# Attention scores from two float32r parts instead of three bfloat16 parts, with even and odd heads in two halves of the array's rows

**Profiler page.** How to read it: one execution, slowest core, us unless ns; L and a number is a source line. 1 busy time by engine, 2 the same in 40 slices (tenths; PEclk the granted TensorE clock), 3 DMA queues, 4 the chain that set the end, 5 groups by cost and what they waited for, 6 DMA issues and landing times. The chain is left out here.

```text
span 1139.6 us, 21424 instructions
## 1 busy us (share of the span) xinstructions
PE 1040.6 (91%) x7511; PEld 484.9 (43%) x7511; DVE 954.1 (84%) x2227; ACT 721.1 (63%) x1357; POOL 288.8 (25%) x323
## 2 busy tenths in 40 slices
PE   4597999999999999999999999999998899999990
PEld 3312334333333333333333333333333677777770
DVE  8896888989898899889999889999943777777873
ACT  3704777677677767767766776776677556666660
POOL 4746760020020011002002000200200354444442
PEclk9957999999999999999999999999999999999995
DMA  4576761220111122032012202200222568666646
GB/s 119 150 235 201 257 205 64 78 67 2 59 68 47 30 82 62 2 105 49 20 29 92 53 22 84 66 2 1 98 68 98 161 199 292 222 220 214 215 129 237
DMA packets 74118, 125.46 MB, mean 110 GB/s; under 512 B 18835, under 2 KB 46299, under 8 KB 70939
## 3 DMA queue, kind: packets, MB, share of 16 engines
q1 hardware_dynamic: 62091, 93.62, 26.2%
q0 software_dynamic: 10368, 29.24, 7.4%
q10 hardware_dynamic: 1552, 1.23, 0.3%
HBM read 72.30 MB, written 50.76 MB: 108 GB/s over the span
## 5 line engine op out<-in xcount | busy, mean ns | idle before, releaser
L921 DVE TENSOR_REDUCE blockmax<-bank 128x1 f32<-128x512 f32 x1024 | 647.1, 682 | 71.0 <-PE bank L653 71.0
L829 ACT ACTIVATE probs<-bank 128x512 f32<-128x512 f32 x1024 | 537.2, 602 | 263.5 <-PE bank L670 262.5
L653 PE MATMUL bank<-k_st,q_st 96*128 96x512 bf16 x1024 | 401.9, 393 | 21.2 <-DVE blockmax L921 15.9
L670 PE MATMUL bank<-q_st,k_st 99*128 99x512 bf16 x1024 | 388.2, 383 | 11.0 <-DMA q_st<-m_parts 8.0
L685 PE MATMUL bank<-probs,vh 128*17 128x256 f32 x4096 | 270.9, 382 | 3.4 <-ACT probs L829 1.0
L670 PEld LDWEIGHTS bank<-q_st,k_st 99*128 99x128 bf16 x1024 | 99.8, 98 | 196.9 <-ACT probs L829 90.9
L653 PEld LDWEIGHTS bank<-k_st,q_st 96*128 96x128 bf16 x1024 | 100.2, 98 | 181.9 <-DVE blockmax L921 123.9
L685 PEld LDWEIGHTS bank<-probs,vh 128*17 128x17 f32 x4096 | 94.3, 96 | 138.4 <-ACT probs L829 68.1
L1314 POOL DMA_INDIRECT y_scratch<-y_row,to_row x92 | 99.7, 1084 | 127.9 <-DVE y_row L1214 101.4
L1295 POOL TENSOR_TENSOR x_res<-att,x_in 128x512 f32<-128x512 f32 x8 | 10.2, 1272 | 440.8 <-DVE att L974 440.8
L1304 POOL DMA_INDIRECT sorted_scratch<-x_row,slot_i x64 | 62.9, 983 | 162.5 <-DVE slot_i L1064 145.1
(11 more groups left out here) (177 smaller groups left out, 757.6 us busy)
## 6 DMA issues: line engine op xcount, KB each, us to landing
w_sb<-w_scratch SPq DMA_DIRECT2D x23, 1024.0 KB, 6.7
sorted_scratch<-blank SPq DMA_DIRECT2D x8, 2112.0 KB, 7.2
w_scratch<-w_hl POOLq DMA_DIRECT2D x24, 512.0 KB, 3.8
w_sb<-w_scratch SPq DMA_DIRECT2D x23, 512.0 KB, 3.7
w_raw<-in_L_ffn_W_dram POOLq DMA_DIRECT2D x24, 256.0 KB, 6.2
q_st<-m_parts SPq DMA_DIRECT2D x384, 0.5 KB
x_sb<-sorted_scratch SPq DMA_DIRECT2D x23, 264.0 KB, 3.6
final<-y_scratch SPq DMA_DIRECT2D x6, 512.0 KB, 7.8
```

The costliest lines, as they stand in the source:

```text
L653: nc.tensor.matmul(ps_m[s % 3][:], q_st[0:ROWS, h % STACKS, q:q + P], k_st[0:ROWS, h % STACKS, 512 * j:512 * j + 512], start=True, stop=Tr ...
L670: nc.tensor.matmul(ps_s[s % 3][:], k_st[0:ROWS + 3, h % STACKS, P * t:P * t + P], q_st[0:ROWS + 3, h % STACKS, q:q + 512], start=True, sto ...
L829: nc.scalar.activation(probs[:, g % PROBS, j, :], ps_s[s % 3][:], ACT.Exp).then_inc(probs_done, 1)
L921: vec.tensor_reduce(blockmax[:, u % 2, c, j:j + 1], ps_m[s % 3][:], AX.X, ALU.max).then_inc(max_done, 1)
```

**Old kernel.**

| what | before |
|---|---|
| median of 3 runs | 1146.13 us |
| profiled execution: time, span | 1141.38 us, 1139.6 us |
| TensorE matmul busy | 1040.6 us (91%) |
| VectorE busy | 954.1 us (84%) |
| ScalarE busy | 721.1 us (63%) |
| GpSimd busy | 288.8 us (25%) |
| reduces of maxima L921 | 1024, 647.1 us busy, 71.0 us idle before them |
| exponentials L829 | 1024, 537.2 us busy, 263.5 us idle before them |

**Reference program.**

```python
x = x + attn(layernorm(x))          # x: (2, 2048, 128) float32
x = x + moe(layernorm(x))           # 8 experts, top 2, hidden 512

def attn(x):                        # H = 8 heads, dk = 16, values of width 128 per head
    xn = (x - mu) * rsqrt(var + eps) * gamma + beta
    q, k, v = heads(xn @ Wq + bq), heads(xn @ Wk + bk), heads(xn @ Wv + bv)
    scores = einsum('bhsd,bhtd->bhst', q, k) / sqrt(dk)
    att = einsum('bhst,bhtd->bhsd', softmax(scores), v)
    return att.reshape(S, B, D, H).sum(axis=-1).reshape(B, S, D)
```

**Patch.** Queries and keys are kept in two float32r parts. Three products of parts remain, so a stack has 48 rows, and two rows subtract the maximum. Even heads lie in partitions 0 to 63 and odd heads in 64 to 127, and the matmuls name that half by `tile_position`; four stacks fit. In the set-up VectorE no longer normalises nor fills the rows of ones (GpSimd normalises, DMAs write the ones), and it makes the two low parts straight from PSUM. GpSimd also normalises in the routing, whose later steps move by two. The buffers of the end lie in tiles that are free by then.

```diff
-PRODUCTS = ((0, 0), (0, 1), (0, 2), (1, 0), (1, 1), (2, 0))
+PRODUCTS = ((0, 0), (0, 1), (1, 0))
 ROWS = DK * len(PRODUCTS)
-STACKS = 3
+MROWS = 2
+HALF = P // 2
+STACKS = 4
+def stack_rows(h, first, count):
+    base = HALF * (h % 2) + first
+    return slice(base, base + count), h // 2 % 2
...
-            nc.tensor.matmul(ps_m[s % 3][:], q_st[0:ROWS, h % STACKS, q:q + P],
-                             k_st[0:ROWS, h % STACKS, 512 * j:512 * j + 512], start=True, stop=True
-                             ).then_inc(max_ps, 1)
+            rows, buf = stack_rows(h, 0, ROWS)
+            nc.tensor.matmul(ps_m[s % 3][:], q_st[rows, buf, q:q + P], k_st[rows, buf, 512 * j:512 * j + 512],
+                             start=True, stop=True, tile_position=(HALF * (h % 2), 0)).then_inc(max_ps, 1)
...
-            nc.tensor.matmul(ps_s[s % 3][:], k_st[0:ROWS + 3, h % STACKS, P * t:P * t + P],
-                             q_st[0:ROWS + 3, h % STACKS, q:q + 512], start=True, stop=True
-                             ).then_inc(score_ps, 1)
+            rows, buf = stack_rows(h, 0, ROWS + MROWS)
+            nc.tensor.matmul(ps_s[s % 3][:], k_st[rows, buf, P * t:P * t + P], q_st[rows, buf, q:q + 512],
+                             start=True, stop=True, tile_position=(HALF * (h % 2), 0)).then_inc(score_ps, 1)
...
-        nc.vector.memset(k_st[ROWS:ROWS + 3, :, :], 1.0)
...
-        def normalise(g):                     # VectorE
-            dve.wait_ge(rstd_done, g + 1)
+        def normalise(g):                     # GpSimd
+            pool.wait_ge(mv_done, g + 1)
+            pool.wait_ge(rstd_done, g + 1)
             for j in range(4 * g, 4 * g + 4):
...
-        def query_out(g): ...                 # with query_rest, query_part3 on VectorE, key_rest, key_part3 on GpSimd
+        def query_low(g):
+            b, c = g // 4, 512 * (g % 4)
+            dve.wait_ge(qh_done, g + 1)
+            nc.vector.scalar_tensor_tensor(out=part[0][1][:, b, c:c + 512], in0=ps_q[g % 2][:], scalar=bq_s[:],
+                                           in1=part[0][0][:, b, c:c + 512].bitcast(F32), op0=ALU.add,
+                                           op1=ALU.subtract).then_inc(ql_done, 1)
+        def key_low(g): ...                   # the same for keys
...
-            if step == 4:
-                vec.tensor_copy(m_parts[:, par, 1, :], negmax_r[:]).then_inc(m2_done, 1)
-            if step == 5:
-                tt(m_parts[:, par, 2, :], negmax_r[:], m_parts[:, par, 1, :], ALU.subtract).then_inc(m_ready, 1)
```

More of the change, by code:

```diff
@@ L36 @@
 PAIR_STEPS = 4 * UNIT
-TAIL = 64
+TAIL = 66
 HC = HID // P
@@ L50 @@
 ROUTE_STEPS = 24
-STACK_SEM = 16 * 2 * 3
-DIRECT_SEM = 16 * 2 * 6
-MROW_SEM = 16 * 3 * 4
+STACK_SEM = 16 * 2 * 2
+DIRECT_SEM = 16 * 2 * 3
+MROW_SEM = 16 * MROWS * 4
 def in_groups(step, g):
@@ L59, in in_groups, with load_stack, place_stack @@
         step(g)
[L62 to L74, removed]
-    for n, (i, j) in enumerate(PRODUCTS):
-        rows = slice(DK * n, DK * n + DK)
-        sp.dma_start(q_st[rows, buf, :], part[0][i][heads, b, :]).then_inc(landed[buf], 16)
-        sp.dma_start(k_st[rows, buf, :], part[1][j][heads, b, :]).then_inc(landed[buf], 16)
+def stack_rows(h, first, count):
+    base = HALF * (h % 2) + first
+    return slice(base, base + count), h // 2 % 2
+def load_stack(sp, parts_d, q_st, k_st, h, landed):
+    for dst, first, src in ((q_st, 0, parts_d[0, h, 0:1].to_broadcast([2, DK, SEQ])),
+                            (q_st, 2 * DK, parts_d[0, h, 1:2]),
+                            (k_st, 0, parts_d[1, h, 0:2]),
+                            (k_st, 2 * DK, parts_d[1, h, 0:1])):
+        rows, buf = stack_rows(h, first, 2 * DK if first == 0 else DK)
+        sp.dma_start(dst[rows, buf, :].bitcast(F32), src).then_inc(landed[h % STACKS], 16)
+def place_stack(sp, part, q_st, k_st, h, landed):
+    b, heads = h // HEADS, slice(DK * (h % HEADS), DK * (h % HEADS) + DK)
+    for n, (i, j) in enumerate(PRODUCTS):
+        rows, buf = stack_rows(h, DK * n, DK)
+        sp.dma_start(q_st[rows, buf, :].bitcast(F32), part[0][i][heads, b, :].bitcast(F32)
+                     ).then_inc(landed[h % STACKS], 16)
+        sp.dma_start(k_st[rows, buf, :].bitcast(F32), part[1][j][heads, b, :].bitcast(F32)
+                     ).then_inc(landed[h % STACKS], 16)
 def setup_programs(nc, ctx, io, parts_d, keep, stacks, vh, bank):
@@ L110, in setup_programs @@
     rstd = sb("rstd", [P, TILES])
-    part = [[sb(f"part{w}{i}", [P, BATCH, SEQ], BF16) for i in range(3)] for w in "qk"]
-    qf, kf = sb("qf", [P, 2, 512]), sb("kf", [P, 2, 512])
-    qr, kr = sb("qr", [P, 2, 512]), sb("kr", [P, 2, 512])
+    part = [[sb(f"part{w}{i}", [P, BATCH, SEQ], F32R) for i in range(2)] for w in "qk"]
+    wq_s, bq_s = sb("wq_s", [P, D]), sb("bq_s", [P, 1])
+    one_rows = sb("one_rows", [KEYB, P])
     ps_t, ps_q, ps_k, ps_v = (bank[3], bank[4]), (bank[0], bank[1]), (bank[2], bank[6]), (bank[5], bank[7])
@@ L121, in setup_programs @@
     q_ps, k_ps, v_ps = sem("q_ps"), sem("k_ps"), sem("v_ps")
-    qf_done, q1_done, qr_done, q2_done, q3_done = [sem(f"{n}_done") for n in ("qf", "q1", "qr", "q2", "q3")]
-    kf_done, k1_done, kr_done, k2_done, k3_done = [sem(f"{n}_done") for n in ("kf", "k1", "kr", "k2", "k3")]
+    qh_done, ql_done, kh_done, kl_done = [sem(f"{n}_done") for n in ("qh", "ql", "kh", "kl")]
+    scaled, one_set = sem("wq_scaled"), sem("one_set")
     v_done, vh_one, ident_zero, ident_done, const_zero, const_done, iota_done, const_out = [
@@ L137, in setup_sync @@
             sp.dma_start(xs[:, 4 * g:4 * g + 4, :], x_t[:, 4 * g:4 * g + 4, :]).then_inc(x_landed[g], 16)
+        sp.wait_ge(one_set, 1)
+        for h in range(STACKS):
+            for i in range(MROWS):
+                rows, buf = stack_rows(h, ROWS + i, 1)
+                sp.dma_start(k_st[rows, buf, :].bitcast(F32).rearrange("a (c s) -> a c s", s=P), one_rows[:]
+                             ).then_inc(ones_landed, 16)
         for b in range(BATCH):
@@ L144, in setup_sync @@
                 if b == 0 and first == 3:
-                    sp.wait_ge(q3_done, done)
-                    sp.wait_ge(k3_done, done)
+                    sp.wait_ge(ql_done, done)
+                    sp.wait_ge(kl_done, done)
                     place_stack(sp, part, q_st, k_st, 0, stack_landed)
-                for i, (sq, sk) in enumerate(((q1_done, k1_done), (q2_done, k2_done), (q3_done, k3_done))):
+                for i, (sq, sk) in enumerate(((qh_done, kh_done), (ql_done, kl_done))):
                     for w, part_done in ((0, sq), (1, sk)):
                         sp.wait_ge(part_done, done)
-                        sp.dma_start(parts_d[w, heads, i, :, cols], part[w][i][:, b, cols]
+                        sp.dma_start(parts_d[w, heads, i, :, cols], part[w][i][:, b, cols].bitcast(F32)
                                      ).then_inc(parts_written[b], 16)
     def setup_gpsimd(pool):
+        nc.gpsimd.memset(one_rows[:], 1.0).then_inc(one_set, 1)
         nc.gpsimd.memset(ident[:], 0.0).then_inc(ident_zero, 1)
@@ L166, in rsqrt @@
                                     exponent[:, 0:4], ALU.pow).then_inc(rstd_done, 1)
[L168 to L179, removed]
+        def normalise(g):
+            pool.wait_ge(mv_done, g + 1)
+            pool.wait_ge(rstd_done, g + 1)
+            for j in range(4 * g, 4 * g + 4):
+                last = nc.gpsimd.tensor_scalar(xs[:, j, :], xs[:, j, :], mv[:, j, 0:1], rstd[:, j:j + 1],
+                                               ALU.subtract, ALU.mult)
+            last.then_inc(xhat_done, 1)
         def constants():
@@ L208, in constants @@
                            ).then_inc(iota_done, 1)
[L210 to L215, removed]
+        for g in range(GROUPS):
+            rsqrt(g)
+            normalise(g)
+        constants()
     def setup_scalar(act):
@@ L235, in norm_out, with query_high, key_high @@
                                  bias=beta_c[:], scale=gamma_c[:]).then_inc(xt_done, 1)
-        def key_out(g):
-            act.wait_ge(k_ps, g + 1)
[L239 to L256, removed]
+        def query_high(g):
+            b, c = g // 4, 512 * (g % 4)
+            act.wait_ge(q_ps, g + 1)
+            nc.scalar.activation(part[0][0][:, b, c:c + 512], ps_q[g % 2][:], ACT.Identity,
+                                 bias=bq_s[:]).then_inc(qh_done, 1)
+        def key_high(g):
+            b, c = g // 4, 512 * (g % 4)
+            act.wait_ge(k_ps, g + 1)
+            nc.scalar.activation(part[1][0][:, b, c:c + 512], ps_k[g % 2][:], ACT.Identity,
+                                 bias=bk_c[:]).then_inc(kh_done, 1)
+        act.wait_ge(qkw_landed, 32)
+        nc.scalar.activation(wq_s[:], wq[:], ACT.Copy, scale=float(DK) ** -0.5).then_inc(scaled, 1)
+        nc.scalar.activation(bq_s[:], bq_c[:], ACT.Copy, scale=float(DK) ** -0.5).then_inc(scaled, 1)
+        act.wait_ge(scaled, 2)
         for i in range(-3, GROUPS + 1):
-            in_groups(key_out, i - 1)
```

(120 more changed lines are left out.)

63 lines of the change are left out of this document (28 added, 35 removed).

**Effect.** The kernel now needs 2.2% more time.

The changed kernel takes 1170.34 us (median of 4 runs, 1166.96 to 1173.44) against 1144.88 us before in the same comparison: ratio 1.0217, 95% interval 1.0173 to 1.0262. The profiled execution took 1166.96 us, its span is 1164.3 us (1139.6 before).

A forecast was written before the change was run, and what follows sets the result against it. TensorE's order was taken to pace the main stage, VectorE close behind and setting the pace after overlap. From 1146 us, 52 us (main stage) and 15 us (set-up) came off: 1079 us, 8 in 10 between 1052 and 1125 us.

The forecast's parts named there:

- 52 us were to come from the main stage: Main stage: scores of one head and maxima of the next run side by side, closing VectorE's gaps; counted as 52 us.
- The set-up term (15 us): Set-up: VectorE is the busy engine; normalising (9.1 us) and the fill of ones (5.2 us) leave it; counted as 15 us.
- the halves overlap: Main stage: if they do, TensorE needs about 0.9 + 1.06 us per four steps.
- VectorE's 2.48 us: Main stage: VectorE's work per four steps, said to set the pace once scores and maxima overlap, against 2.83 us before.
- a turn through ScalarE: Main stage: score, two exponentials and next value product after each value product, nearly as long; one reason for counting only 52 us.
- the fifth of the steps: Main stage: with a lead of 52 of 64 steps, overlap holds for about four fifths; the other fifth gains nothing.
- The strongest way to the other side: A TensorE that waits more loses its clock; value products double to 2.1 us per four steps, about 1300 us; slower 0.05.
- the prediction's own 1.96 us: Main stage: TensorE's need per four steps if scores and maxima overlap, given as about 0.9 + 1.06 us.
- 1125 us: Whole kernel: time if the two halves do not overlap and the set-up alone is gained; also the range's upper end.

**Why the kernel became slower, and where the prediction failed.**

The kernel went from 1144.88 us to 1170.34 us, where 1079 us had been predicted: 52 us were to come from the main stage and 15 us from the set-up. Neither came: the scores began 17.8 us later, and the time from the first to the last exponential grew by 10.3 us. Against the forecast the main stage is the larger miss (62 us, the start 33 us); against the kernel before, the start is the larger loss.

**Main cause: the scores start 17.8 us later, because transfers crowd the DMA engines just when the first row maxima have to be written.** The first exponential moved from 96.0 to 113.8 us; the whole span grew by 24.7 us. In the changed kernel GpSimd is done with its set-up earlier and starts the experts' weights at 45 us instead of 56 us, among the stores of the parts, which are now float32 (two parts of 4 bytes an element instead of three of 2 bytes, a third more). TensorE waited 29.6 us for the maxima's transfers. With the weights held until these had landed, the first exponential came at 92.1 us and the time fell to 1149.76 us; with the weights started at 58 us, at 100.4 us and 1157.59 us; with the maxima's transfers on ScalarE's queue, at 100.5 us and 1157.44 us. All three point to contention and queue order, not to the engines' set-up work. So 13.4 of the 17.8 us belong to the weights' earlier start. The 4.4 us that are left may be the larger parts' own; no run isolates them.

**The set-up term (15 us) had the wrong path.** The prediction took VectorE as what bounds the set-up and counted the normalising and the fill of ones that leave it. VectorE did come to the first reduce 4.9 us earlier (at 52.2 us instead of 57.1 us). But what ended last before the first score was a DMA, with a wait that the trace of before already showed (7.2 us in which the first scores waited for the maxima's transfers). Taking work off the compute engines did nothing for these transfers, and with its new work GpSimd came to the experts' weights earlier, which then competed with them.

**The main stage: the halves overlap, as predicted, but the pace after that was mis-sized.** The prediction said that VectorE's 2.48 us would then set the pace of four steps, with some loss, and counted 52 us. The time between first and last exponential rose from 774.5 to 784.7 us instead. A score and a maximum do start together, and TensorE's busy time fell from 1040.6 to 1017.6 us; but a round of four steps only went from 2.84 to 2.72 us. Scores and maxima have three banks each, and TensorE takes its work in order: three of each go out after the value products of a round, the fourth waits for the first exponential and the first reduce, and the next value products stand behind it. The chain is exponential 0.60, hand-over and the maximum beside it 0.18, until the value products begin 0.42, value products 0.99, until the next exponential begins 0.53: 2.72 us, and as much by way of the reduces. The Trainium skill, "TensorEngine Tiling (Array Packing)", section "Key Properties", says that changing the tiling mode drains TensorE, where two tiles of one mode work independently. The trace agrees with the second part: matmuls in the two halves start together (484.06 us). For the first part, from the last maximum to the value products in column tiles pass 0.42 us, against 0.31 us before the change, where they began at 483.87 us behind this maximum; which part of either is a drain no run here separates.

```profile
483.56 0.38 PE L653 MATMUL bank<-k_st,q_st 96*128 96x512 bf16 x1
```

The prediction did see a turn through ScalarE that was "nearly as long" and took it for the wait of the value products on their probabilities. That was wrong in kind: issued one step later, the value products left the round at 2.73 us. Issued in two halves, eight instructions after every second step instead of sixteen after every fourth, they let it fall to 2.44 us, VectorE reduced without gaps, and the time fell by 22 us to 1148.29 us. So the limit of the overlapping rounds is the ring of three banks with the long value products in it; the number of banks itself was not varied.

**The steps in one half: counted as no gain, they are a loss.** The prediction set the fifth of the steps in which scores and maxima are of the same head at no gain, with 0.216 us for a float32r matmul, taken from the experts' stage. One after the other a float32r matmul of 48 or 50 rows in such a half begins every 0.235 us, against 0.22 us before, and a round takes 3.06 us against 2.84 us. With the maxima 64 steps ahead, where no step has both in one half, a head without routing took 44.2 us instead of 45.4 us, and the kernel 1153.39 us. Before the change a head took 45.5 us: of the 1.3 us that could be had, these rounds take back 1.2 us.

**The clock.** The strongest way to the other side was named as a TensorE that loses its clock in the whole main stage, for about 1300 us. (The sum is too low: the prediction's own 1.96 us, doubled for each of 256 rounds of 2.83 us, gives about 1400 us. Likewise 1146 less the 15 us of the set-up is 1131 us, not 1125 us.) That did not happen: it was granted 1.00 from 150 to 600 us. The first head did pay. TensorE was idle for 29.6 us up to 113 us; its clock was 0.50 (1.2 GHz, the lower of its two levels) and stayed so until about 135 us, although from 115 us on its matmuls filled the time. Before the change it rose at about 100 us, some 5 us after the first scores. The first head took 53.2 us instead of 48.5 us, which is 4.7 of the 10.3 us by which the main stage grew. The late start alone does not explain this: with the maxima 64 steps ahead instead of 52 the scores began later still, at 117.8 us, and the first head took 45.5 us at a mean clock of 0.93. Why the clock rose so late is open. Later it fell for a time in single heads with routing: one took 54.4 us at 0.94, where others took 52.2 us at 1.00. With the maxima 64 steps ahead three such heads took 53.5 to 57.2 us at 0.82 to 0.90, two others 50.4 us at 1.00, so that the clock took back part of what that change gained.

What is not settled: the three changes that gained most (weights later, maxima 64 steps ahead, value products in halves) were not tried together, so it is not shown that their gains (20.6, 17 and 22 us) add up. None of them alone made the kernel faster than before: the best, value products in halves, came out level with it (ratio 0.9994).

**What to carry to other kernels.**

Before counting what a faster engine gains, follow the ring of buffers. With three banks and TensorE working in order, the fourth block after the value products waited here for the first consumer, and the loop (consumer, hand-over, long piece, first block) set the pace at 2.72 us although the matmuls inside it overlapped; cutting the long piece in two gave 2.44 us. Where a set-up ends in a DMA, as here, work taken off an engine may only bring other traffic forward: look which small transfer the next stage waits for, and keep bulk traffic that nobody needs yet behind it. Where two things run side by side only if they lie in different places, make that so in every step; here twelve steps in 64 undid most of the gain of the others.

**What was not expected of the hardware.**

GpSimd took 793 ns to normalise a 128x128 tile with a mean and a scale for each partition (346 ns on VectorE before), while it splits a 128x512 tile with two constants in 619 ns. The normalising so took 3.12 us of GpSimd time for each group of 512 tokens in the set-up:

```profile
L190 POOL TENSOR_SCALAR xs<-xs,mv,rstd 128x128 f32<-128x128 f32 x32 | 25.0, 793 | 1.4 <-POOL rstd L183 1.3 <-DVE mv L285 0.2
...
L1253 POOL TENSOR_SCALAR w_hl<-w_raw 128x512 fp32r<-128x512 f32 x7 | 4.3, 619 | 28.6 <-DMA w_raw<-in_L_ffn_W_dram 28.5
```

A weight load of 48 rows in float32r takes 0.18 to 0.19 us in the trace, against 0.10 us for 96 rows in bfloat16. From the first score after the value products to its exponential pass 0.53 us (484.06 to 484.59 us) instead of 0.42 us (482.03 to 482.45 us before the change).
